# Token rows scattered straight to their expert slots, in place of a table of ids

## What was changed

Each group's payload is scattered from its buffer straight to the slots of its rows, in a DRAM tensor with a region for each expert. The table of ids, the write in token order and the look-up per quad are gone. There are three payload buffers and three slot columns in place of two. The weight copies wait for the payloads to be copied in place of written. Of the DRAM tensor one row is cleared ahead, where before the whole table of ids was. In the expert phase the output row numbers of a quad (`aim`) are made apart from `combine`, ahead of it.

```diff
-            sp.dma_start(ids_dram, no_ids).then_inc(ids_cleared, 16)
+            unowned = (EXPERTS - 1) * REGION - 1
+            sp.dma_start(rows_dram[unowned:unowned + 1, :], no_ids[0:PAY, :].rearrange("n a -> a n")) \
+                .then_inc(row_cleared, 16)
...
-                sp.dma_start(rows_dram[ds(g * T, T), :], payload[place][0:T, :]).then_inc(rows_written[place], 16)
...
-            write_rows(G, G % 2)
+            load_patches(G)
...
             sp.wait_ge(tables_steps, TABLE_READY)
-            sp.wait_ge(rows_written[0], 16 * (GROUPS // 2 + 1))
-            sp.wait_ge(rows_written[1], 16 * (GROUPS // 2))
+            sp.wait_ge(payload_copied, 2 * GROUPS)
...
-            def scatter_ids(g, place):
+            def scatter_rows(g):
...
+                i = g % PAYLOADS
+                pool.wait_ge(payload_copied, 2 * g + 2)
+                settled()
+                pool.wait_ge(normed2_made, g + 1)
+                settled()
+                pool.wait_ge(prob_made, g + 1)
+                settled()
                 pool.wait_ge(route_steps, ROUTE_STEPS * g + ROUTE_STEPS)
                 settled()
-                slots = bass.IndirectOffsetOnAxis(slot[0:T, place:place + 1], 0)
-                nc.gpsimd.indirect_dma_start(ids_dram[:, :], slots, token_ids[0:T, g:g + 1], None) \
-                    .then_inc(ids_scattered[place], 16)
+                nc.gpsimd.indirect_dma_start(rows_dram[:, :], bass.IndirectOffsetOnAxis(slot[0:T, i:i + 1], 0),
+                                             payload[i][0:T, :].bitcast(i32), None).then_inc(rows_scattered[i], 16)
...
-            def find(q):
...
-                nc.gpsimd.indirect_dma_start(token_of[:, r:r + 1], None, ids_dram[:, :],
-                                             bass.IndirectOffsetOnAxis(source_rows[:, q:q + 1], 0)) \
-                    .then_inc(ids_gathered[r], 16)
...
-                nc.gpsimd.indirect_dma_start(gathered_rows[r], None, rows_dram[:, :],
-                                             bass.IndirectOffsetOnAxis(token_of[:, r:r + 1], 0)) \
+                nc.gpsimd.indirect_dma_start(gathered_rows[r].bitcast(i32), None, rows_dram[:, :],
+                                             bass.IndirectOffsetOnAxis(source_rows[:, q:q + 1], 0)) \
                     .then_inc(gathered[r], 16)
...
-            find(0)
-            find(1)
...
+            fetch(0)
...
+            def aim(q):
+
+                dve.wait_ge(gathered[q % RING], turns(q, RING))
+                if q >= 2:
+                    dve.wait_ge(stored, 16 * (q - 1))
+                if q:
+                    dve.wait_ge(target_made, q)
+                v.scalar_tensor_tensor(target_f[:, :], gathered_rows[q % RING][:, PAY - 1:PAY], col("trash_out"),
+                                       live[:, q:q + 1], ALU.subtract, ALU.mult).then_inc(target_diff, 1)
+                dve.wait_ge(target_diff, q + 1)
+                v.tensor_tensor(target[:, q % 2:q % 2 + 1], target_f[:, :], col("trash_out"), ALU.add) \
+                    .then_inc(target_made, 1)
...
                     copy_w2(before1, before3, q, 0)
+                    aim(q - 1)
             copy_w2(before1, before3, QUADS - 1, 1)
             combine(QUADS - 2)
+            aim(QUADS - 1)
             combine(QUADS - 1)
```

More of the change, by code:

```diff
@@ L36 @@
 IN_FLIGHT = 6
+PAYLOADS = 3
 VALUES = 2 * HEADS * HEAD
@@ L156, in vit_layer @@
         weightedT = tokens_phase.take(KE * T)
-        payload = [tokens_phase.take(PAY) for _ in range(2)]
+        payload = [tokens_phase.take(PAY) for _ in range(PAYLOADS)]
         normed2T = tokens_phase.take(KE * T)
@@ L173, in vit_layer @@
         slot_f = sb("slot_f", 1)
-        slot = sb("slot", 2, i32)
-        token_ids = sb("token_ids", GROUPS, i32)
-        token_of = sb("token_of", RING, i32)
+        slot = sb("slot", PAYLOADS, i32)
         target_f = sb("target_f", 1)
@@ L236, in vit_layer @@
         ranked, payload_copied = sem("ranked"), sem("payload_copied")
-        ids_cleared = sem("ids_cleared")
-        ids_scattered, rows_written = ([sem(f"{name}_{i}") for i in range(2)] for name in ("ids_scattered", "rows_written"))
+        row_cleared = sem("row_cleared")
+        rows_scattered = [sem(f"rows_scattered_{i}") for i in range(PAYLOADS)]
         tables_steps = sem("tables_steps")
-        ids_gathered, gathered = (
-            [sem(f"{name}_{r}") for r in range(RING)] for name in ("ids_gathered", "gathered"))
+        gathered = [sem(f"gathered_{r}") for r in range(RING)]
         stored = sem("stored")
@@ L256, in vit_layer @@
         own_rank = sem("own_rank")
-        rows_dram = nc.dram_tensor("rows_dram", (GROUPS * T, PAY), f32).ap()
-        ids_dram = nc.dram_tensor("ids_dram", (EXPERTS * REGION + P, 1), i32).ap()
+        rows_dram = nc.dram_tensor("rows_dram", (EXPERTS * REGION + P, PAY), i32).ap()
         b1_dram = nc.dram_tensor("b1_dram", (EXPERTS, HIDDEN), f32).ap()
@@ L385, in step @@
                     sp.dma_start(b1_dram.rearrange("e (f n) -> (e f) n", n=P), b1_turned).then_inc(b1_written, 16)
-                if runs(t, 5):
-                    write_rows(t - 5, 1 - place)
             for t in range(GROUPS - 2):
@@ L443, in add_beta, with fill_payload @@
                 nc.gpsimd.tensor_tensor(h, h, beta, ALU.add).then_inc(beta_added, 1)
-            def fill_payload(g, place):
-                if later(g, 2):
-                    pool.wait_ge(rows_written[place], 16 * (g // 2))
+            def fill_payload(g):
+                if g >= PAYLOADS:
+                    pool.wait_ge(rows_scattered[g % PAYLOADS], 16 * (g // PAYLOADS))
                     settled()
@@ L454, in fill_payload @@
                 settled()
-                nc.gpsimd.tensor_copy(payload[place][0:T, 0:EMBED], hidden_of(g)).then_inc(payload_copied, 1)
-                nc.gpsimd.tensor_copy(payload[place][0:T, PAY - 1:PAY], col("token", T, g)) \
+                nc.gpsimd.tensor_copy(payload[g % PAYLOADS][0:T, 0:EMBED], hidden_of(g)).then_inc(payload_copied, 1)
+                nc.gpsimd.tensor_copy(payload[g % PAYLOADS][0:T, PAY - 1:PAY], col("token", T, g)) \
                     .then_inc(payload_copied, 1)
-            def scatter_ids(g, place):
-                if g >= 2:
-                    pool.wait_ge(ids_scattered[place], 16 * (g // 2))
-                    settled()
+            def scatter_rows(g):
[6 more added lines that the diff above has]
+                settled()
                 pool.wait_ge(route_steps, ROUTE_STEPS * g + ROUTE_STEPS)
                 settled()
-                slots = bass.IndirectOffsetOnAxis(slot[0:T, place:place + 1], 0)
-                nc.gpsimd.indirect_dma_start(ids_dram[:, :], slots, token_ids[0:T, g:g + 1], None) \
-                    .then_inc(ids_scattered[place], 16)
+                nc.gpsimd.indirect_dma_start(rows_dram[:, :], bass.IndirectOffsetOnAxis(slot[0:T, i:i + 1], 0),
+                                             payload[i][0:T, :].bitcast(i32), None).then_inc(rows_scattered[i], 16)
             def step(t, place):
@@ L475, in step @@
                 if t == 4:
-                    pool.wait_ge(ids_cleared, 16)
-                    pool.wait_ge(constants_made, 6)
+                    pool.wait_ge(row_cleared, 16)
                 if runs(t, 1):
@@ L480, in step @@
                 if runs(t, 4):
-                    fill_payload(t - 4, place)
+                    fill_payload(t - 4)
                 if runs(t, 5):
-                    scatter_ids(t - 5, 1 - place)
+                    scatter_rows(t - 5)
             def finish():
                 inverse_deviations(GROUPS + 1)
-                scatter_ids(G - 3, 1)
-                fill_payload(G - 2, 0)
-                fill_payload(G - 1, 1)
+                scatter_rows(G - 3)
+                fill_payload(G - 2)
+                fill_payload(G - 1)
                 inverse_deviations(GROUPS + 2)
-                scatter_ids(G - 2, 0)
+                scatter_rows(G - 2)
                 inverse_deviations(GROUPS + 3)
-                fill_payload(G, 0)
-                scatter_ids(G - 1, 1)
-                scatter_ids(G, 0)
+                fill_payload(G)
+                scatter_rows(G - 1)
+                scatter_rows(G)
             pool.wait_ge(dve_ready, 2)
             steps(pool, step, finish)
-            def find(q):
[L503 to L506, removed]
-                nc.gpsimd.indirect_dma_start(token_of[:, r:r + 1], None, ids_dram[:, :],
-                                             bass.IndirectOffsetOnAxis(source_rows[:, q:q + 1], 0)) \
-                    .then_inc(ids_gathered[r], 16)
             def fetch(q):
@@ L516, in fetch @@
                     settled()
-                pool.wait_ge(ids_gathered[r], turns(q, RING))
-                settled()
-                nc.gpsimd.indirect_dma_start(gathered_rows[r], None, rows_dram[:, :],
```

(85 more changed lines are left out.)

## The program it belongs to

```python
h = tok(x)                                    # patches @ W.T + b, class token, position
h = h + attn(layernorm(h))                    # 16 heads, ends in a layer norm with gamma, beta
t = layernorm(h).reshape(-1, 256)
route_prob = softmax(t @ switch_w + switch_b)
routes = argmax(route_prob)                   # one expert of 8 for each row
y = gelu(t @ w1[e] + b1[e]) @ w2[e] + b2[e]   # e = routes, 256 -> 1024 -> 256
h = h + y * max(route_prob)
```

## Where the time went without the edit

| | |
|---|---|
| time, median of 3 (lowest to highest) | 297.79 us (295.58 to 299.5) |
| the profiled execution: time, span | 296.66 us, 294.6 us |
| TensorE matmul busy | 248.4 us (84%) |
| VectorE, ScalarE, GpSimd busy | 179.1, 175.6, 105.4 us |
| mean granted TensorE clock | 0.916 of full speed |
| chain that ended last: TensorE, ScalarE, DMA | 63%, 12%, 10% of the span |

### Its profile

How to read it: one execution, slowest core, us unless ns; L and a number is a source line. 1 busy time by engine, 2 the same in 40 slices (tenths; PEclk the granted TensorE clock), 3 DMA queues, 4 the chain that set the end, 5 groups by cost and what they waited for, 6 DMA issues and landing times.

```text
span 294.6 us, 7562 instructions
## 1 busy us (share of the span) xinstructions
PE 248.4 (84%) x2505; PEld 170.0 (58%) x2505; DVE 179.1 (61%) x510; ACT 175.6 (60%) x597; POOL 105.4 (36%) x133
## 2 busy tenths in 40 slices
PE   8469899999999999996957228077999999999992
PEld 7358686877878878785745118023455544444451
DVE  1134366676877778776465581504677788777751
ACT  1025976977979779797682030244766676676540
POOL 0120202305134052251413630456465666664212
PEclk9889999999999999999885555669999999999998
DMA  7863956656325194100101122577887887878500
GB/s 209 260 251 141 369 193 251 255 225 216 132 95 200 42 390 150 30 24 9 34 1 34 32 41 24 164 217 257 271 257 235 275 249 228 272 238 283 158 20 36
DMA packets 17713, 49.87 MB, mean 169 GB/s; under 512 B 2986, under 2 KB 3528, under 8 KB 15628
## 3 DMA queue, kind: packets, MB, share of 16 engines
q1 hardware_dynamic: 13452, 37.82, 37.3%
q0 software_dynamic: 4224, 11.58, 12.9%
HBM read 45.38 MB, written 4.03 MB: 168 GB/s over the span
## 4 chain that ended last, share of the span: by engine, by line
PE 63%; ACT 12%; DMA 10%; issue 5%; DVE 4%; SPq 3%; POOL 2%; DVEq 0%; POOLq 0%; ACTq 0%
PE bank L983 13%; PE bank L1002 12%; ACT arena L618 7%; PE bank L768 5%; PE bank L789 5%; PE bank L824 4%; DMA b_sb<-in_b_dram 4%; PE bank L1014 4%; PE bank L814 4%; PE bank L810 4%; DMA ids_dram<-token_ids,slot 3%; PE bank L848 3%; PE bank L856 3%; PE bank L800 2%; ACT arena L605 2%
## 5 line engine op out<-in xcount | busy, mean ns | idle before, releaser
L618 ACT ACTIVATE arena<-bank,top 111x111 f32<-111x111 f32 x176 | 59.1, 389 | 21.5 <-DVE top L1102 21.5
L433 POOL TENSOR_SCALAR var_eps<-moments 111x3 f32<-111x3 f32 x15 | 4.0, 264 | 110.7 <-DVE moments L1057 110.6
L983 PE MATMUL bank<-expert_weights,arena 128*32 x88 | 41.6, 615 | 1.6 <-ACT arena L710 1.1
L618 ACT ACTIVATION_READ_ACCUMULATOR arena<-bank,top 111x1 f32 x176 | 42.7, 243 | 0.0
L1002 PE MATMUL bank<-arena 128*32 128x256 f32 x528 | 42.2, 381 | 0.0
L1002 PE MATMUL bank<-expert_weights,arena 128*32 x176 | 41.7, 380 | 0.1
L983 PE MATMUL bank<-arena 128*32 128x512 f32 x264 | 41.8, 615 | 0.0
L695 ACT ACTIVATE arena<-expert_weights 128x1024 f32 x22 | 23.2, 1057 | 22.6 <-PE bank L983 12.2
L1102 DVE TENSOR_REDUCE top<-bank 111x4 f32<-111x444 f32 x44 | 24.2, 612 | 10.7 <-PE bank L814 10.7
L1002 PEld LDWEIGHTS bank<-expert_weights,arena 128*32 128x32 f32 x176 | 18.4, 110 | 19.5 <-issue 8.3
L702 ACT ACTIVATE arena<-expert_weights 128x1024 f32 x22 | 23.1, 1055 | 9.7 <-PE bank L1002 9.7
(11 more groups left out here) (126 smaller groups left out, 534.3 us busy)
## 6 DMA issues: line engine op xcount, KB each, us to landing
expert_weights<-in_experts_dram SPq DMA_DIRECT2D x16, 1024.0 KB
arena<-in_experts_dram SPq DMA_DIRECT2D x22, 512.0 KB
arena<-in_patches_dram SPq DMA_DIRECT2D x10, 333.0 KB, 2.9
rows_dram<-arena SPq DMA_DIRECT2D x11, 222.9 KB
arena<-in_w_embed_dram SPq DMA_DIRECT2D x3, 256.0 KB, 4.4
arena<-in_w_qk_dram SPq DMA_DIRECT2D x1, 512.0 KB
arena<-in_rows_dram SPq DMA_DIRECT2D x1, 512.0 KB, 4.4
arena<-in_masks_dram SPq DMA_DIRECT2D x1, 344.3 KB
```

The lines of the kernel that those rows point to most:

```text
L618: ins = nc.scalar.activation(probs[0:T, n * T:(n + 1) * T], scores[r][0:T, j * T:(j + 1) * T], ACT.Exp, bias=top[0:T, n:n + 1], accum_out= ...
L983: ins = mm(p_hidden[half][rows_of(strip), :], xT[:, k * P + strip * STRIP:k * P + (strip + 1) * STRIP], w1, start=(k == 0), stop=(k == KE ...
```

## Measured

Faster: a run takes 1.0% less time than it did.

The changed kernel takes 294.39 us (median of 5, 293.71 to 295.71) where the kernel before takes 297.79 us (295.58 to 299.5): a ratio of 0.9898 with a 95% interval of 0.985 to 0.9945, so 1.6 to 4.5 us faster. All ratios here compare fast executions with fast ones, so they differ a little from the quotients of the medians, which are taken over all executions.

The account below looks back on a forecast made before the run. Between the phases only a chain of three transfers (ids' scatter, look-up, row fetch) was taken to bound the kernel, TensorE idle. 5.7 + 3.3 - 1.5 + 0.3 + 0.7 = 8.5 us, so 297.8 becomes 289.3 us, between 286.0 and 293.5.

Parts of the forecast that it names:

- The look-up of 5.7 us leaves the path, and 1.5 us go to the first fetch meeting the weight load: Between token and expert phase: removing the ids' look-up gains 5.7 us; the earlier third strip's load meets the fetch, costing 1.5.
- The scatter of rows lands in 5.5 us in place of 8.83, a gain of 3.3 us: Between the phases: the last scatter, now of 2 KB rows with no other write beside it, lands 3.3 us sooner.
- The ids' scatter was slow because it shares the engines with the row writes: Last scatter of ids in the kernel before: its 8.83 us to landing was put beside row writes sharing the engines.
- A shorter idle stretch brings the clock back sooner, 0.7 us: TensorE's wait between the phases: less idle time may restore the clock sooner, gaining about 0.7 us.
- 0.3 us at the end: End of the kernel: the two row-number instructions leave the last chain, gaining 0.3 us.
- In the token phase, nothing: Token phase: the third buffer takes waits only from engines that are not the limit, so no gain.
- The rival of the forecast: Scattered rows land slowly and delay token-phase loads about a microsecond per group, giving back 5.7 us: near 303 us.

## Review

### Why the prediction was wrong

The forecast was 289.3 us, between 286.0 and 293.5; the kernel takes 294.39 us, so the direction was right and the gain well short of the forecast.

**The main cause is that a scatter of 111 rows is carried by few of the 16 DMA engines.** In the changed kernel the scatter of the last group's rows took 10.05 us from its issue, and TensorE waited for it. With 112 rows sent in place of 111, the last one to a spare slot, and nothing else changed but some zeroing at the start, scatters at that place landed in 3.1 us and the kernel took 286.7 us, 0.9624 of the kernel before, in place of 0.9898. With 118 rows, 2 times 59, the last scatter took 11.56 us and the kernel 298.01 us; with 113 rows, a prime, 18.44 us and 309.08 us (one execution each; the kernel before took 297.15 and 299.32 us beside them). Neither bytes nor the count as such orders these times, but the largest divisor up to 16 does: 16 for 112, 3 for 111, 2 for 118, 1 for 113. The Trainium skill, DMA: Bandwidth & Descriptors, section Why a DMA increments its semaphore by 16 and not by 1, states it so: a copy runs on the largest number of engines up to 16 that divides the slowest dimension of both sides; it names an exception for some direct copies issued by GpSimd. The traces agree, and these scatters follow the rule: with 111 rows one scatter alone in flight used 20.9% of the engines' time over 4.5 us, and with 112 rows each scatter filled five to nine tenths of it for about a microsecond. The packets in the traces, counted one by one, show the number of engines: of a scatter in the token phase with 111 rows the packets that carry rows lie three at a time for 3.4 of 5.0 us, with 118 rows two at a time for 6.0 of 6.8 us, with 113 rows one at a time for 5.1 of the 5.2 us looked at, and with 112 rows 15 or 16 at a time at the height of its 1.6 us.

Step by step:

- *The look-up of 5.7 us leaves the path, and 1.5 us go to the first fetch meeting the weight load.* Right. From the landing of the scatter to the landing of the first fetch it went from 9.23 to 4.24 us, a gain of 5.0 us where 4.2 were forecast. Of the 5.7 us only 0.7 were given back: 0.1 in the fetch (3.37 us against 3.25, beside the weight load) and 0.6 between the landing and the fetch's issue. The weight copies, forecast some 5 us earlier, came 3.4 us earlier counted from the conversion of the experts' numbers, the last step ahead of the filler products.
- *The scatter of rows lands in 5.5 us in place of 8.83, a gain of 3.3 us.* This is the step that failed. It took 10.05 us, a loss of 1.2, which is 4.5 us off and accounts for most of the miss. The estimate came from a scatter of 128 rows that landed in 2.42 us, scaled by its bytes. But 128 rows use all engines (the packets of that store lie 16 at a time) and 111 do not. The trace of before had a nearer transfer, the writes of 111 payload rows in token order: the packets of the last two ran from 171.4 to 182.1 us, some 5.4 us for each, mostly three at a time. Written with 112 rows each, these writes landed in 2.8 us.
- *The ids' scatter was slow because it shares the engines with the row writes.* Mostly right. In the kernel before, with the row writes alone on 112 rows, the last ids landed in 5.92 us in place of 8.83; with the ids on 112 too, in 4.10. The medians of the 11 scatters are 5.5, 3.8 and 3.6 us. So the 111 rows of the ids themselves cost little in most groups; what slowed them was the 111 rows of the writes, and the change kept that count.
- *A shorter idle stretch brings the clock back sooner, 0.7 us.* Not with 111 rows: TensorE stood idle for 4.00 us after its filler products, the granted clock fell to 0.5 in that stretch, and its first products took 1.06 us (the lower level, 1.2 GHz) as before. With 112 rows there was no idle stretch, the clock, at 1.0 from the end of the filler products on, did not fall, the first product took 0.61 us (2.4 GHz), and the first 16 products 1.96 us in place of 3.68.
- *0.3 us at the end.* 0.2 us.
- *In the token phase, nothing.* Right for 111 rows: from 66 to 126 us TensorE is busy for 11.87 or 11.88 us of each 12 us, before and after.

Summed with the measured terms, 5.0 - 1.2 + 0 + 0.2 = 4.0 us, beside a measured 3.4 us. The forecast put TensorE's first turn of fetched rows 184.9 - 177.8 = 7.1 us after that conversion. With 112 rows it came after 6.88 us (before 14.61, changed kernel 10.83). So the path was seen rightly for a scatter on all engines, but that the numbers are so close is partly luck: with 112 rows the scatter had landed before the fetch could be issued, and the turn waited for the filler products alone, which in the kernel before too ended 184.80 - 177.82 = 6.98 us after the conversion. The gain was then 3.8% of the time, some 11 us, where 8.5 were forecast.

The rival of the forecast, that scattered rows land as slowly as rows and ids did before, was true of the landing, but not of the token phase: patch loads landed in 3.0 us (2.9 before), and TensorE was as busy as before, so the kernel still gained. That the third buffer is what kept the scatters off TensorE's path is likely, but no run has the change with two.

What stays open: of the 8 us between 111 and 112 rows the profiles place about 5.5, namely 3.95 in the stretch up to the first turn and some 1.5 in the first quad, whose products run faster; behind them TensorE waits for a load of experts' weights with either count (4.06 and 4.53 us). For the rest the profiled executions differ in their start (2.2 us) and in when the clock first fell in the token phase (140.4 us with 111 rows, 149.4 with 112), and the same work around these falls took 25.89 us from 139.33 on and 23.17 from 137.10 on; no run ties either to the rows, and the rest isn't assigned.

### What to carry to other kernels

Before pricing a new transfer by another one, match the number of rows, not only the bytes: look at the share of the 16 engines that it uses while it is alone in flight. A share that stays mostly at one to two tenths, as here with 111 rows, is a reason to look whether the row count has a large divisor up to 16, and a row or two of padding to a multiple of 16 can be worth more than the redesign itself; here one row in 111 was worth 2.7%, and the change 1%. A chain of small transfers is priced as a chain: with the row writes of the kernel before sent as 112 rows, the ids landed 2.9 us sooner, but the look-up behind them, now beside a weight load that had come forward, took 6.75 us in place of 4.80, and the time stayed (0.9992).

### What the runs showed of the hardware that was not expected

The landing of a scatter of 2,056-byte rows goes with the rows per engine. The transfers' view from 60 to 180 us gives the median time to landing of 11 scatters, for 112, 111, 118 and 113 rows in turn (a kernel each):

```profile
rows_dram<-arena,slot POOLq DMA_INDIRECT x11, 3.2
```

```profile
rows_dram<-arena,slot POOLq DMA_INDIRECT x11, 7.9
```

```profile
rows_dram<-arena,slot POOLq DMA_INDIRECT x11, 10.1
```

```profile
rows_dram<-arena,slot POOLq DMA_INDIRECT x11, 17.0
```

With 7, 37, 59 and 113 rows to an engine that is close to a line: (17.0 - 3.2) / (113 - 7) = 0.13 us for each row, which would give 7.1 and 10.0 us in the middle, where 7.9 and 10.1 were measured.

GpSimd's own instruction for the scatter grows in the same order. By the view of the tile (duration in ns, lowest, median, highest) the median of 11 is 1,482 ns for 111 rows, in the changed kernel, and 1,791 ns for 118; for 112 and 113 rows:

```profile
L451 POOL DMA_INDIRECT rows_dram<-arena,slot x11: 942/1082/1282, 69.8 to 170.6; - x11
```

```profile
L451 POOL DMA_INDIRECT rows_dram<-arena,slot x11: 2361/2510/2622, 72.0 to 179.9; - x11
```

Small packets come with it: in the changed kernel 260 of 310 packets around one scatter were under 512 bytes, although each row has 2,056; with 112 rows it was 48 of 240 for three scatters. Counted by size, one scatter has 234 packets of 8 bytes with 111 rows, 406 with 118 and 840 with 113, which is 13 times 18, 14 times 29 and 15 times 56; with 112 rows it has none. That is what comes out if each engine without rows moves an 8-byte packet wherever an engine with rows moves a 4,112-byte packet of two rows (37, 59 and 113 rows make 18, 29 and 56 pairs). What these packets are for the traces do not show.
